# Decay matrices of a chunked state-space layer: rows broadcast by DMA and masked on GpSimd, in place of matmuls

## What was changed

The prologue transposes the log decays of all chunks into rows (8 more transposes, two ScalarE copies) and stores them as 128 blocks of 8 heads x 128 positions in DRAM; the split in three bfloat16 parts and the place for them in the record go. In the main loop ScalarE issues for each chunk a DMA that puts the block's 4 KB into all 128 partitions of `dec`, GpSimd adds the mask in place, and ScalarE takes the exponentials in place, eight heads in two lots as before. The matmuls for the mask and the rows, their PSUM bank and the transposes of the packed rows go.

```diff
-REC_LA = REC_NW + XT
-PARTS = 3
-LAW = 32
-REC = REC_LA + NC * LAW // 2
-
-C_ID, C_LE, C_GT, C_NEG, C_HOT, C_K = 0, P, 2 * P, 3 * P, 4 * P, 4 * P + HG * P
+REC = REC_NW + XT
+
+C_ID, C_LE, C_GT, C_NEG, C_K = 0, P, 2 * P, 3 * P, 4 * P
...
+            la_rows = d["la"].rearrange("(f g s c) h t -> f s c g h t", f=2, g=G, s=2)
             sp.wait_ge(s_rec, 1)
             sp.dma_start(d["rec"], rec[:]).then_inc(s_dec, 16)
+            for b in range(CHUNKS // 2):
+                if b % 4 == 0:
+                    sp.wait_ge(s_lac, b // 4 + 1)
+                for half in range(2):
+                    n = 2 * b + half
+                    sp.dma_start(la_rows[n // 8, n % 8 // NC, n % NC], tmp_rows[half * H:(half + 1) * H, b, :]).then_inc(s_lad, 16)
             sp.wait_ge(s_dec, 16)
+            sp.wait_ge(s_lad, 16 * CHUNKS)
...
+            for b in range(2):
+                act.wait_ge(s_lat, b + 1)
+                nc.scalar.activation(tmp_rows[:, 4 * b:4 * b + 4, :], PT[b][:].rearrange("p (b t) -> p b t", t=P),
+                                     ACT.Copy).then_inc(s_lac, 1)
...
-            cur = la
-            for n in range(PARTS):
-                link(nc.vector.tensor_copy(part[:, n], cur[:]))
-                if n + 1 < PARTS:
-                    link(nc.vector.tensor_tensor(tmp[:], cur[:], part[:, n], ALU.subtract))
-                    cur = tmp
-            recb = rec[:].rearrange("p u w -> p (u w)").bitcast(BF16).rearrange("p (u w) -> p u w", w=2 * REC)
-            recb = recb[:, :, 2 * REC_LA:2 * REC].rearrange("p (f g s) (c n h) -> p f s g c n h", f=2, s=2, n=LAW // HG, h=HG)
-            for n in range(PARTS):
-                s4 = part[:, n].rearrange("p (f s c) (g h) -> p f s g c h", f=2, s=2, h=HG)
-                for f in range(2):
-                    for s in range(2):
-                        last = nc.vector.tensor_copy(recb[:, f, s, :, :, n, :], s4[:, f, s])
-            link(last)
...
+            pe.wait_ge(s_pdec, 3)
+            la_cols = la[:].rearrange("p c h -> p (c h)")
+            for b in range(2):
+                pe.wait_ge(s_ddec, 3 + b)
+                for n in range(4):
+                    last = nc.tensor.transpose(PT[b][:, n * P:(n + 1) * P], la_cols[:, (4 * b + n) * P:(4 * b + n + 1) * P], ident32[:])
+                last.then_inc(s_lat, 1)
...
-        ps = [ctx.enter_context(nc.psum_tensor(f"m_ps{i}", [P, 512], F32)) for i in range(8)]
-        p_proj, p_out, p_x, p_misc, p_dec, p_y, p_v = ps[0:2], ps[2], ps[3], ps[4], ps[5], ps[6], ps[7]
+        ps = [ctx.enter_context(nc.psum_tensor(f"m_ps{i}", [P, 512], F32)) for i in range(7)]
+        p_proj, p_out, p_x, p_misc, p_y, p_v = ps[0:2], ps[2], ps[3], ps[4], ps[5], ps[6]
...
+            def decay_rows(k):
+
+                at_least(act, g_split, k)
+                row = d["la"][bass.ds(k, 1)].rearrange("k h t -> k (h t)")
+                nc.scalar.dma_start(dec[:].rearrange("p h t -> p (h t)"), row.to_broadcast([P, HG * P])).then_inc(dec_full, 16)
+
             def decay_exps(k, s, c, b):
 
-                act.wait_ge(dec_done, 2 * k + b + 1)
                 if b == 0:
-                    at_least(act, g_split, k)
-                for h in range(4):
-                    i = 4 * b + h
-                    last = nc.scalar.activation(dec[:, i, :], p_dec[:, h * P:(h + 1) * P], ACT.Exp,
-                                                bias=record(s, A_NLA, c)[:, i:i + 1])
+                    act.wait_ge(dec_masked, k + 1)
+                for i in range(4 * b, 4 * b + 4):
+                    last = nc.scalar.activation(dec[:, i, :], dec[:, i, :], ACT.Exp, bias=record(s, A_NLA, c)[:, i:i + 1])
                 last.then_inc(exp_done, 1)
-
-            def la_out(v, vp):
-
-                act.wait_ge(la_tr, v + 1)
-                at_least(act, dec_done, 2 * NC * (v - 1))
-                nc.scalar.activation(laT[:, vp, :], p_la, ACT.Copy).then_inc(la_ready, 1)
...
+                        if c < NC - 1 or ahead:
+                            decay_rows(k + 1)
...
-                        if c == NC - 2 and ahead:
-                            la_out(v + 1, 1 - s)
...
+            def mask_rows(k):
+
+                pool.wait_ge(dec_full, 16 * (k + 1))
+                nc.gpsimd.tensor_tensor(dec[:], dec[:], neg[:].unsqueeze(1).to_broadcast([P, HG, P]),
+                                        ALU.add).then_inc(dec_masked, 1)
+
+            mask_rows(0)
...
+                        if not (last and s == 1 and c == NC - 1):
+                            mask_rows(k + 1)
...
-            def la_transpose(v, s, arrived):
-
-                pe.wait_ge(rec_full[s], arrived)
-                at_least(pe, g_done, NC * v - 1)
-                nc.tensor.transpose(p_la, rec[:, s, REC_LA:REC].bitcast(BF16), identb[:]).then_inc(la_tr, 1)
-
-            def decays(k, v, s, c, b):
-
-                if b == 0 and c == 0:
-                    pe.wait_ge(la_ready, v + 1)
-                at_least(pe, exp_done, 2 * k + b)
-                nc.tensor.matmul(p_dec[:], identb[:], neg[:].unsqueeze(1).to_broadcast([P, 4, P]), start=True, stop=False)
-                rows = slice(c * LAW, (c + 1) * LAW)
-                for h in range(4):
-                    i = 4 * b + h
-                    last = nc.tensor.matmul(p_dec[:, h * P:(h + 1) * P], hot[rows, i * P:(i + 1) * P], laT[rows, s, :],
-                                            start=False, stop=h == 3)
-                last.then_inc(dec_done, 1)
-
             for h in range(2 * NU):
                 half_unit(0, 0, h, lambda q: q + 1)
-            la_transpose(0, 0, 16)
-            decays(0, 0, 0, 0, 0)
...
                         fill(0)
-
-                        decays(k, v, s, c, 1)
...
-                        if c == NC - 2 and ahead:
-                            la_transpose(v + 1, 1 - s, 16 * (j + 1) if s == 0 else 16 * (j + 2))
-                        if c < NC - 1:
-                            decays(k + 1, v, s, c + 1, 0)
-                        elif ahead:
-                            decays(k + 1, v + 1, 1 - s, 0, 0)
...
+        "la": nc.dram_tensor("la_scratch", [STEPS * 2 * NC, HG, P], F32).ap(),
...
-            "identb": sb("identb", [P, P], BF16),
-            "neg": sb("neg", [P, P], BF16),
-            "hot": sb("hot", [P, HG * P], BF16),
+            "neg": sb("neg", [P, P]),
```

More of the change, by code:

```diff
@@ L115, in prologue @@
         la = sb("la", [P, CHUNKS, H])
-        part = sb("part", [P, PARTS, CHUNKS, H], BF16)
         rec = sb("rec", [P, 2 * STEPS, REC])
         zst = sb("zst", [P, GC])
+        tmp_rows = tmp[:].rearrange("p c h -> p (c h)").rearrange("p (b t) -> p b t", t=P)
         ps = [ctx.enter_context(nc.psum_tensor(f"p_ps{i}", [P, 512], F32)) for i in range(8)]
@@ L134, in prologue @@
         s_dec, s_ddec, s_pdec = sem("dec"), sem("ddec"), sem("pdec")
+        s_lat, s_lac, s_lad = sem("lat"), sem("lac"), sem("lad")
         block = ctx.enter_context(nc.Block())
@@ L289, in _ @@
             nc.vector.tensor_copy(keep["ident16"][:], cst[:, C_ID:C_ID + P])
[L290 to L293, removed]
+            link(nc.vector.tensor_copy(keep["neg"][:], cst[:, C_NEG:C_NEG + P]))
             nc.vector.tensor_scalar(nwall[:], nwall[:], SCALE, None, ALU.mult).then_inc(s_init, 1)
@@ L513, in main_loop @@
     xn, W, ident32, stage = keep["xn"], keep["W"], keep["ident32"], keep["stage"]
-    ident16, identb, neg, hot, cw, halo = (keep[k] for k in ("ident16", "identb", "neg", "hot", "cw", "halo"))
+    ident16, neg, cw, halo = (keep[k] for k in ("ident16", "neg", "cw", "halo"))
     with ExitStack() as ctx:
@@ L540, in main_loop @@
         bs16 = sb("bs16", [P, 2, P], F16)
-        laT = sb("laT", [NC * LAW, 2, P], BF16)
         rec = sb("rec", [P, 2, REC])
@@ L545, in main_loop @@
         sumsq, var, rstd, mhalf = norms[:, 0:2], norms[:, 2:4], norms[:, 4:6], norms[:, 6:7]
-        ps = [ctx.enter_context(nc.psum_tensor(f"m_ps{i}", [P, 512], F32)) for i in range(8)]
-        p_proj, p_out, p_x, p_misc, p_dec, p_y, p_v = ps[0:2], ps[2], ps[3], ps[4], ps[5], ps[6], ps[7]
+        ps = [ctx.enter_context(nc.psum_tensor(f"m_ps{i}", [P, 512], F32)) for i in range(7)]
+        p_proj, p_out, p_x, p_misc, p_y, p_v = ps[0:2], ps[2], ps[3], ps[4], ps[5], ps[6]
         p_misc16 = p_misc[:].bitcast(F16)
-        p_miscb = p_misc[:].bitcast(BF16)
         p_bs = p_misc16[:, 0:2 * P].rearrange("p (h n) -> p h n", h=2)
-        p_la = p_miscb[:, 0:P]
         p_cb = p_misc[:, 2 * P:3 * P]
@@ L561, in main_loop @@
         state_full, state_stored = sem("state_full"), sem("state_stored")
-        proj_done, xtr_done, misc_done, dec_done, inter_done, snew_done, intra_done, ztr_done, out_done = (
-            sem(n) for n in ("proj_done", "xtr_done", "misc_done", "dec_done", "inter_done", "snew_done",
+        proj_done, xtr_done, misc_done, inter_done, snew_done, intra_done, ztr_done, out_done = (
```

(11 more changed lines are left out.)

## What the kernel has to compute

```python
# x [1, 2048, 1024]; H = 64 heads of 64 channels, G = 8 groups, state size 128
xn = layernorm(x)
proj = xn @ in_proj_w.T                    # gate, conv input (x, B, C), dt
xBC = silu(causal_conv4(conv_input) + conv_bias)
dt = softplus(dt + dt_bias); dA = exp(-exp(A_log) * dt)
for t in range(2048):                      # per head
    state = state * dA[t] + (dt[t] * x[t]) outer B[t]
    y[t] = state @ C[t] + x[t] * D
out = (group_rmsnorm(y) * norm_weight * silu(gate)) @ out_proj_w.T
ffn = xn @ W_base.T + b_base + sum_e sparsemax(router)_e * (xn @ A_e) @ B_e
result = x + out + ffn
```

## Baseline

| | before |
|---|---|
| median of 3 runs | 3358.5 us (3355.14 to 3363.74) |
| span of the profiled execution | 3358.6 us |
| TensorE matmul busy | 3187.0 us (95%) |
| VectorE busy | 2531.6 us (75%) |
| ScalarE busy | 1901.1 us (57%) |
| GpSimd busy | 341.2 us (10%) |
| TensorE busy from 330 to 3300 us | 1136.55 + 1734.66 us |
| granted TensorE clock, 330 to 1500 and 1500 to 3300 us | 1.00 and 0.99 of full speed |
| DMA | 188.96 MB, mean 56 GB/s |
| chain that ended last | PE 53%, DVE 17%, issue 11%, ACT 8% |
| matmuls of log-decay rows (128 columns) | 1024, 100.8 us busy |
| mask matmuls (512 columns) | 256, 97.6 us busy |
| transposes of packed log decays | 32, 7.0 us busy |

### Its profile

The page is one execution under the profiler, slowest core; times in us unless marked ns, Lnnn a source line. Parts: engine busy times, 40 slices in busy tenths (PEclk is TensorE's granted clock), DMA queues, the critical chain, the costliest instruction groups (busy, mean ns, idle before and its releaser), DMA issues.

```text
span 3358.6 us, 56267 instructions
## 1 busy us (share of the span) xinstructions
PE 3187.0 (95%) x19484; PEld 1582.4 (47%) x19484; DVE 2531.6 (75%) x4158; ACT 1901.1 (57%) x3481; POOL 341.2 (10%) x406
## 2 busy tenths in 40 slices
PE   6997999999999999999999899999999999999996
PEld 3553444444444444444444444444444444444443
DVE  5665687878788787878788687878788787878775
ACT  2102566656566565656666465656566565656663
POOL 0000001101011010101111001101011010101101
PEclk8998999999999999999999999999999999999997
DMA  4423111102010111101013211102010111102001
GB/s 154 163 70 137 48 49 49 49 25 68 31 45 31 50 49 50 49 32 61 31 70 107 99 49 50 49 25 68 31 45 31 50 49 50 49 26 67 31 7 54
DMA packets 55248, 188.96 MB, mean 56 GB/s; under 512 B 6400, under 2 KB 10624, under 8 KB 54272
## 3 DMA queue, kind: packets, MB, share of 16 engines
q1 hardware_dynamic: 54912, 184.72, 16.1%
HBM read 153.57 MB, written 31.13 MB: 55 GB/s over the span
## 4 chain that ended last, share of the span: by engine, by line
PE 53%; DVE 17%; issue 11%; ACT 8%; DVEq 1%; DMA 0%; ACTq 0%; POOL 0%; SPq 0%; POOLq 0%
PE m_ps L1054 49%; DVE m_conv L923 4%; DVE W_hl L888 3%; ACT m_dec L761 2%; ACT W_hl L710 2%; DVE m_dec L990 2%; DVE m_y L1023 1%; DVE m_dtx L978 1%; PE m_ps L1109 1%; DVE m_conv L919 1%; DVE m_xs L1029 1%; PE m_ps L1091 1%; ACT m_z L844 1%; DVE m_wx L993 1%; PE m_ps L1105 1%
## 5 line engine op out<-in xcount | busy, mean ns | idle before, releaser
L1054 PE MATMUL m_ps<-xn_hl,W_hl 128*128 128x512 f16 x4608 | 1053.4, 381 | 15.5 <-PEq L80 15.5
L1054 PE MATMUL m_ps<-W_hl,m_zT 128*128 128x512 f16 x3072 | 714.6, 383 | 17.3 <-DVE m_zT L941 15.1
L1054 PE MATMUL m_ps<-W_hl,xn_hl 128*128 128x512 f16 x3072 | 694.2, 379 | 0.0
L1054 PEld LDWEIGHTS m_ps<-xn_hl,W_hl 128*128 128x128 f16 x4608 | 440.1, 98 | 513.5 <-issue 26.1
L1054 PEld LDWEIGHTS m_ps<-W_hl,m_zT 128*128 128x128 f16 x3072 | 299.4, 99 | 393.2 <-DVE m_zT L941 24.3
L1054 PEld LDWEIGHTS m_ps<-W_hl,xn_hl 128*128 128x128 f16 x3072 | 292.8, 98 | 339.7
L923 DVE SCALAR_TENSOR_TENSOR m_conv<-m_raw,m_cwg,m_conv 128x512 f32<-128x512 f32 x576 | 433.0, 752 | 22.1
L949 DVE SCALAR_TENSOR_TENSOR m_acc<-m_ps,m_norms,m_acc 128x512 f32<-128x512 f32 x256 | 191.4, 748 | 249.0 <-PE m_ps L1054 248.8
L761 ACT ACTIVATE m_dec<-m_ps,m_rec 128x128 f32<-128x128 f32 x1024 | 291.0, 366 | 32.0 <-PE m_ps L1109 30.5
L842 ACT ACTIVATE m_z<-m_y 128x512 f16<-128x512 f32 x128 | 80.7, 630 | 345.1 <-DVE m_y L1023 345.1
L871 POOL TENSOR_TENSOR m_dtx<-m_dtx,m_rec 128x512 f32<-128x512 f32 x128 | 133.6, 1043 | 1108.7 <-DVE m_dx L981 1108.7
(11 more groups left out here) (140 smaller groups left out, 4092.2 us busy)
## 6 DMA issues: line engine op xcount, KB each, us to landing
stage_w<-in_w_proj SPq DMA_DIRECT2D x160, 512.0 KB, 3.6
stage_w<-in_w_out SPq DMA_DIRECT2D x64, 512.0 KB, 4.9
p_xrow<-in_x SPq DMA_DIRECT2D x16, 512.0 KB, 4.5
part_scratch<-p_orow SPq DMA_DIRECT2D x16, 512.0 KB, 2.9
m_acc<-part_scratch SPq DMA_DIRECT2D x4, 2048.0 KB, 9.1
out<-m_acc SPq DMA_DIRECT2D x4, 2048.0 KB, 6.7
stage_w<-in_w_base SPq DMA_DIRECT2D x8, 512.0 KB, 4.4
xn_scratch<-xn_hl SPq DMA_DIRECT2D x2, 2048.0 KB, 11.2
```

Source lines behind the costliest of these rows:

```text
L1054: last = nc.tensor.matmul(out, lhs(a), rhs(b), start=first and n == 0, stop=stop and n == 2)
```

## Timing with the edit

New time over old: 1.0375, so slower.

The kernel after took 3484.6 us (median of 4 runs, 3480.2 to 3488.4) against 3359.1 us (3355.1 to 3363.7): 1.0375 times the time before, 95% interval 1.036 to 1.039.

A forecast was written before the change was run, and what follows sets the result against it. The prediction took TensorE, busy 97% of the time, to bound the main loop. From 3358 us it took 190 us of gross gain and added 50 us for waits and VectorE: about 3220 us, range 3175 to 3290.

The forecast's parts named there:

- Both on engines with room: Main loop, per chunk: a 512 KB broadcast and a GpSimd pass of about 2.1 us come in, on engines with room.
- The gross gain of 190 us: TensorE, main loop: decay-matrix work out 164 us, idle at mask matmuls 21, packed-row transposes 7; about 190 us gained.
- The broadcast and its way: Main loop: 512 KB lands in 3.6 us, masked rows ready about 1530.8; ScalarE about 2 us late, 1 to 1.5 slack.
- The 50 us given back: Main loop: 50 us taken off the gain for late-ScalarE waits and for VectorE, busy 18 of then 22 us per chunk.
- The prologue, put at zero: Before the main loop: 6 us of VectorE splitting traded for transposes and sixteen small stores, net zero.
- The strongest way to slower: Main loop: broadcast lands 5 us later than plain load, ScalarE holds back, TensorE waits 3 us per chunk; 3550 us; slower 0.08.

## Afterwards

### Why the prediction was wrong

**The main cause: the GpSimd pass over 1,024 columns of SBUF stops VectorE.** In the changed kernel 128 passes of 2.35 us (median) run on GpSimd, and VectorE is busy 2751.6 us, against 2522.6 us with the pass taken out and 2531.6 us in the kernel before. VectorE products, convolution taps and three-column copies within SBUF that start during a pass end only after it (one copy that began within 0.02 us of a pass's start kept its time): a 512-column product about 0.55 us after (normally 0.69 us long, it took 2.21 us), a copy of three columns 0.03 us after (normally 0.16 us, it took up to 2.3 us). Those with an operand in PSUM keep their time. With the pass taken out (and the mask and the bias of the exponentials left out, as in the next two kernels) it took 3311.5 us, 0.984 of before, in place of 3484.6; a wait of 2.9 us without such traffic in the pass's place left it at 3315.1; the pass brought back in a shorter form of 1.9 us, with nobody waiting for its result, gave 3418.5; and the kernel before with an unused pass added took 3436.4 against 3362.1 us. VectorE delays the ScalarE conversions and copies behind it, and TensorE's wait for one small ScalarE copy is 183.2 us, against 80.0 us with the pass taken out and 30.0 us in the kernel before.

The Trainium skill has this in "SBUF — State Buffer", section "Who interferes with whom": GpSimd has no port pair of its own but shares VectorE's second one, which is an exclusive lock for a whole instruction, and a VectorE instruction with two SBUF inputs contends with a GpSimd instruction that reads SBUF, one with at most one SBUF input outside the two-port modes does not. The trace agrees: in the changed kernel 384 executions of two products with a PSUM operand never exceeded 0.752 us, the gating product with two SBUF operands reached 2.77 us. Two things it does not settle. A copy of three columns, with one SBUF input, was stopped too, and no trace shows in which mode it ran. And not every GpSimd instruction that reads SBUF had this effect: with four powers of 128x1 (0.71 us each) in the pass's place the same gating product took at most 0.731 us, and VectorE was busy 2523.4 us; there the measurement decides.

**"Both on engines with room."** This is the step that failed: the prediction put the broadcast and the pass there. It took GpSimd's 10% busy share for free room and priced the pass by its duration on GpSimd's own timeline alone, 2.1 us (measured 2.35), from a 512-column GpSimd product of the kernel before. The two such products in each chunk cost VectorE little, and the prediction did not ask what VectorE did beside them. The timeline of a chunk of the kernel before (start us, duration us, engine, line) answers that:

```profile
1535.98 0.68 DVE L984 TENSOR_TENSOR m_y<-m_ps,m_rec 128x512 f32<-128x512 f32 x1
1536.14 1.05 POOL L871 TENSOR_TENSOR m_dtx<-m_dtx,m_rec 128x512 f32<-128x512 f32 x1 [8.45 <-DVE m_dx L981]
1536.58 0.68 DVE L941 COPY m_zT<-m_ps 128x1024 f16<-128x1024 f16 x1
1537.15 1.04 POOL L873 TENSOR_TENSOR m_xs<-m_xs,m_rec 128x512 f32<-128x512 f32 x1
1537.18 1.21 DVE L990 TENSOR_TENSOR m_dec<-m_dec,m_ps 128x1024 f32<-128x1024 f32 x1
...
1538.31 0.68 DVE L993 TENSOR_TENSOR m_wx<-m_dtx,m_wx 128x512 f16<-128x512 f32 x1
```

The products run from 1536.14 to 1538.19 us beside three VectorE instructions that each read PSUM (`m_ps`); the next one within SBUF starts at 1538.31. The new pass, started by the landing of a DMA, falls on the state split, the gating product and the convolution. In the next chunk the kernel before shows the stop itself, beside the second product:

```profile
1559.53 1.04 POOL L873 TENSOR_TENSOR m_xs<-m_xs,m_rec 128x512 f32<-128x512 f32 x1
1559.73 1.92 DVE L888 SCALAR_TENSOR_TENSOR W_hl<-stage_w,W_hl 128x1024 f16<-128x1024 f32 x1
```
```profile
L888 DVE SCALAR_TENSOR_TENSOR W_hl<-stage_w,W_hl x157: 1210/1218/1924, 308.0 to 3138.9; 128x1024 f16<-128x1024 f32 x157
```

This splitting of weights stays within SBUF and normally takes 1.22 us. Over the whole trace of the kernel before, 46 of its 221 executions (a second form included) were lengthened in this way, by 30 us together. So the price could have been read before the change. What the new pass takes from VectorE, 229 us between the kernels with and without it, is 74% of its 310.5 us.

**The gross gain of 190 us.** The prediction added 164 us (two stretches of 0.64 us in each of 128 chunks), 21 us in which TensorE stood idle before the mask matmuls, and 7 us of transposes. Mis-sized. With matmuls, broadcast and pass all gone (and the log decays left out) the kernel took 3261.3 us, 0.971 of before, a gain of 97 us. TensorE's busy time fell by 151 us, not by 171 (164 and 7); its idle time rose by 57 us where 21 us of idle time were booked as gain. In this loop TensorE was busy 97% of the time and yet was not the only limit: the chain that ended last in the kernel before was 53% TensorE, 17% VectorE and 8% ScalarE.

**The broadcast and its way.** The prediction had the 512 KB land in 3.6 us and ScalarE about 2 us late in some chunks. The landing was right: 3.7 us against 3.6 forecast, 3.3 to 4.5 over all 128. That ScalarE would be late was right too (it waited 52.4 us for the pass), but it costs nothing: a wait of 2.9 us with no pass, or making it wait for a pass of 1.9 us that runs anyway (3420.9 against 3418.5 us), did not move the time by more than the intervals. The broadcast itself costs about 46 us (3311.5 us with it, 3261.3 without, each against its own runs of before). Whether that is its issue on ScalarE's queue (128 times 0.34 us, 44 us), its traffic or TensorE's granted clock (0.977 against 0.983 in the two traces) was not settled. A wait of ScalarE for the landing does not show among its waits, and the clock alone is unlikely: the kernel with the four powers in the pass's place has the broadcast too, and took 3315.1 us at 0.983.

**The 50 us given back.** The prediction took them off the gain for late ScalarE and busy VectorE. The loss behind TensorE's lighter load alone, before any broadcast, used them up (57 us of added idle time), and nothing was left for the broadcast and the pass.

**The prologue, put at zero.** Nearly: the main loop's first matmul starts at 301.8 us (303.6 with the pass taken out) and no longer at 306.9.

**The strongest way to slower.** The prediction's rival gave 3550 us by a broadcast that lands 5 us later than a plain load. The side was the right one, the mechanism was not: no broadcast took more than 4.5 us.

The sum as measured, in shares of the time before: matmuls out (with the slower exponentials that come with it) -0.029, broadcast +0.014, pass +0.053, together +0.0375. Of the pass's share, 0.032 came with a 1.9 us pass that nobody awaits and 0.021 with its true form.

### What to carry to other kernels

Before moving elementwise work to an idle GpSimd, list what VectorE does in the stretch where it will fall: here it was free beside instructions that read PSUM, while instructions within SBUF that began during it stood still, and three quarters of the pass had to be booked on VectorE as well. The sign in a profile is a maximum far above the median of VectorE instructions whose ends line up with the end of a GpSimd one; the kernel before had it already, 1.92 us over a median of 1.22. Work taken from the busiest engine of an in-order pipeline can bring less than its duration: here, where VectorE and ScalarE held a quarter of the chain, 97 us of an estimated 192.

### What was not expected of the hardware

- An instruction of three columns, 0.16 us by its median, took up to 2.35 us beside a GpSimd pass: what is stopped need not be large. One form escaped: a one-column scaling (`m_norms`, 128x1) that started while a pass ran, once in the kernel after and four times with the 1.9 us pass that nobody awaits, took its 0.15 us.
- GpSimd's instructions lengthened too: its power of 128x1, 549 ns on average before, took 666 ns in the kernel after, and single mask passes 2.87 us in place of 2.35. The trace shows what stood beside them: each of the 40 passes longer than 2.40 us began while a VectorE instruction within SBUF was under way, and none of the 45 that began beside one reading PSUM, or of the 11 that began beside none, was that long.
- GpSimd's add of 1,024 columns took 2.35 us in place in float32, and 1.90 us with two reads of a 128-column mask and a bfloat16 output. In place is not what makes the difference: zero read from one column and added in place took 1.89 us at the least.
- A DMA that puts the same 4 KB into 128 partitions landed in 3.7 us, as fast as a plain load of 512 KB (3.6 us).
